# Attention with the value product in two halves of tokens, banks chosen from a table of durations, and maxima ordered by query block

## The diff under test

`pv` becomes two steps, one for each half of the queries (`c`). In layer 0 half 0 of block `k` is issued after head 2 of block `k` + 1 and half 1 after head 3; in layer 1 both come after head 3, as before. Each half is copied to `OT` and transposed by itself: half 0 from block 3 on, in the middle of its group. The maxima go through the query blocks in order, all heads of one together. At build time a model of the engines with a table of durations picks the bank of each score and maximum; the rotation is gone.

```diff
--- before
+++ after
-        COVER, PV_LAG = 13, (3, 3)
+        COVER = 13
+        PV_AT = (((1, 2), (1, 3)), ((1, 3), (1, 3)))
+        OTR_AT = (((7, 1), (4, 2)), ((6, 0), (3, 0)))
         def steps(L):
-            order = [(i, j) for j in range(4) for i in (1, 5, 0, 4, 3, 7, 2, 6)]
+            order = [(i, j) for i in range(TB) for j in range(4)]
             todo = []
             for g in range(1, NQ) if L == 0 else ():
@@ -478,19 +480,23 @@
             todo += [("msc", NQ - 1), ("ms", NQ - 1)] if L == 0 else []
             lead = 2 + COVER if L == 0 else 0
             seq, todo = todo[:lead], todo[lead:]
-            for g in range(NQ):
+            for g in range(NQ + 1):
                 for n in range(TB * 4):
                     k, j = n // 4, n % 4
-                    seq.append(("st", g, k, j))
-                    if j == PV_LAG[L] and (g or k):
-                        seq.append(("pv", g, k - 1) if k else ("pv", g - 1, TB - 1))
+                    if g < NQ:
+                        seq.append(("st", g, k, j))
                     while todo:
                         seq.append(todo.pop(0))
                         if seq[-1][0] == "max":
                             break
-                    if g and k == 4 and j == 2:
-                        seq += [("otr", g - 1, 0), ("otr", g - 1, 1)]
-            return seq + [("pv", NQ - 1, TB - 1), ("otr", NQ - 1, 0), ("otr", NQ - 1, 1)]
+                    for c, (late, at) in enumerate(PV_AT[L]):
+                        of = g * TB + k - late
+                        if j == at and 0 <= of < NQ * TB and (c or of % TB < 4):
+                            seq.append(("pv", of // TB, of % TB, c))
+                    for half in range(2):
+                        if (k, j) == OTR_AT[L][half] and 0 <= g - half < NQ:
+                            seq.append(("otr", g - half, half))
+            return seq
         STEPS = {L: steps(L) for L in range(2)}
...
-        bank, bank_free, last_reader, last_taken = {}, {}, {}, {}
-        def oldest(choices):
-            return min(choices, key=lambda banks: max(last_taken.get(k, -1) for k in banks))
+        bank, bank_free, last_reader = {}, {}, {}
+        class Forecast:
+            HOP, FREE = 0.17, 0.06
+            def __init__(self):
+                self.pe = self.act = self.dve = self.pool = self.rows = 0.0
+                self.free, self.done = {}, {}
+            def until(self, banks):
+                return max(self.free.get(k, 0.0) for k in banks)
+            def choose(self, choices):
+                now = [banks for banks in choices if len(banks) == 1 and self.until(banks) <= self.pe]
+                if now:
+                    return max(now, key=lambda banks: (self.free.get(banks[0] ^ 1, 0.0), self.until(banks)))
+                return min(choices, key=self.until)
+            def products(self, banks, cost, since=0.0):
+                self.pe = max(self.pe, self.until(banks), since) + cost
+                return self.pe + self.HOP
+            def read_by_act(self, banks, since, cost):
+                self.act = max(self.act, since) + cost
+                for k in banks:
+                    self.free[k] = self.act + self.FREE
+                return self.act + self.FREE
+            def read_by_dve(self, banks, since, cost):
+                self.dve = max(self.dve, since) + cost
+                for k in banks:
+                    self.free[k] = self.dve + self.FREE
+                return self.dve + self.FREE
+        def moving(w):
+            return 0.03 + 0.00043 * max(w, 100)
         def take(key, banks, reader, label):
             bank[key] = banks[0]
             waits = []
             for k in banks:
-                last_taken[k] = len(bank)
                 if k in last_reader and last_reader[k] not in waits:
                     waits.append(last_reader[k])
                 last_reader[k] = (reader, label)
...
+            plan = Forecast()
             for st in STEPS[L]:
                 key = (L, b) + st
                 narrow = [(k,) for k in (6, 7, 0, 1, 2, 3)]
                 wide = ((0, 1), (2, 3), (6, 7))
                 if st[0] == "max":
-                    for c in range(len(max_chunks(st[2]))):
+                    for c, (c0, w) in enumerate(max_chunks(st[2])):
                         max_mm.plan(key + (c,))
                         max_red.plan(key + (c,))
-                        take(key + (c,), oldest(narrow), max_red, key + (c,))
+                        banks = plan.choose(narrow)
+                        take(key + (c,), banks, max_red, key + (c,))
+                        ready = plan.products(banks, moving(w) + (0.09 if c0 + w == (st[2] + 1) * P else 0.0))
+                        plan.rows = plan.read_by_dve(banks, ready, 0.14 + 0.00107 * w)
                 elif st[0] == "msc":
+                    plan.done[st] = plan.read_by_dve((), plan.rows, 0.9)
                     ms_ready.plan((L, b, "ms", st[1]))
                 elif st[0] == "ms":
                     for what in (ms_tr, mt_ready):
                         what.plan(key)
                     m_out.plan(key, 16)
                     m_rows.plan(key, 64)
-                    take(key, oldest(narrow), mt_ready, key)
+                    banks = plan.choose(narrow)
+                    take(key, banks, mt_ready, key)
+                    ready = plan.products(banks, 0.29, plan.done[("msc", st[1])])
+                    plan.done[st] = plan.read_by_dve(banks, ready, 0.2) + 4.5
                 elif st[0] == "st":
                     st_done.plan(key)
                     reader = p_dve if on_vector(L, st) else p_act
                     reader.plan(key)
                     p_mask.plan(key)
-                    take(key, oldest(wide if st[2] < 4 else narrow), reader, key)
+                    _, g, k, j = st
+                    banks = plan.choose(wide if k < 4 else narrow)
+                    take(key, banks, reader, key)
+                    w = S - k * P
+                    ready = plan.products(banks, moving(w) if k >= 4 else moving(512) + moving(w - 512),
+                                          plan.done.get(("ms", g), 0.0))
+                    ready = max(ready, plan.done.get(("pv", (g * TB + k - 2) // TB, (k - 2) % TB, 1), 0.0))
+                    read = (plan.read_by_dve(banks, ready, 0.34 + 0.0018 * w) if on_vector(L, st) else
+                            plan.read_by_act(banks, ready, 0.17 + 0.00083 * w))
+                    plan.pool = max(plan.pool, read) + 0.3
+                    plan.done[st] = plan.pool + plan.FREE
                 elif st[0] == "pv":
                     pv_done.plan(key)
-                    if st[2] == TB - 1:
+                    _, g, k, c = st
+                    since = max(plan.done[("st", g, k, 3)], plan.done.get(("evac", g - 1, c), 0.0) if k == 0 else 0.0)
+                    plan.done[st] = plan.products((4,), 0.05 + 0.00205 * (512 * (c + 1) - max(k * P, 512 * c)), since)
+                    if k == 4 * c + 3:
                         o_evac.plan(key)
+                        plan.done[("evac", g, c)] = plan.read_by_act((), plan.done[st], 0.6)
                 elif st[0] == "otr":
                     o_tr.plan(key)
                     on_ready.plan(key)
-                    take(key, (6 + st[2],), on_ready, key)
+                    banks = (6 + st[2],)
+                    take(key, banks, on_ready, key)
+                    ready = plan.products(banks, 0.6, plan.done[("evac",) + st[1:]])
+                    plan.read_by_dve(banks, ready, 0.65)
             for t in range(TB):
                 on_tr.plan((L, b, t))
                 ont_hi.plan((L, b, t))
...
-                    if st[0] == "pv" and st[2] == TB - 1:
+                    if st[0] == "pv" and st[2] == 4 * st[3] + 3:
+                        _, g, k, c = st
                         pv_done.wait(act, key)
-                        if st[1] > 0:
-                            o_tr.wait(act, (L, b, "otr", st[1] - 1, 1))
-                        if key == (0, 0, "pv", 0, TB - 1):
+                        if g:
+                            o_tr.wait(act, (L, b, "otr", g - 1, c))
+                        if key == (0, 0, "pv", 0, 3, 0):
                             act.wait_ge(zeroed, 16 * ZEROINGS)
-                        act.activation(OT[:, :], PS[:, 4:6, :].rearrange("p a c -> p (a c)"),
-                                       ACT.Copy).then_inc(o_evac.sem, 1)
+                        act.activation(OT[:, 512 * c:512 * c + 512], PS[:, 4 + c, :], ACT.Copy).then_inc(o_evac.sem, 1)
...
                     elif st[0] == "pv":
-                        _, g, k = st
+                        _, g, k, c = st
                         p_mask.wait(pe, (L, b, "st", g, k, 3))
                         if k == 0 and g:
-                            o_evac.wait(pe, (L, b, "pv", g - 1, TB - 1))
-                        for c in range(2):
```

(26 more changed lines are left out.)

## The program it belongs to

```python
scores = einsum('bhqd,bhkd->bhqk', Q, K) / scale        # layer 0
attn = softmax(where(causal, scores, -inf))
out = einsum('bhqk,bhkd->bhqd', attn, V)
...
attn = where(mask, einsum('bqhd,bkhd->bhqk', q, k) ** 2, 0.0)   # layer 1
o = einsum('bhqk,bkhd->bqhd', attn, v)
z = attn.sum(-1)
o = o / (z + EPS)
```

## Where the time went without the edit

| | |
|---|---|
| time, median of 3 | 2181.28 us (2180.31 to 2185.84) |
| the profiled execution: time, span | 2178.64 us, 2177.0 us |
| granted TensorE clock, mean | 0.927 |
| busy: TensorE, VectorE, ScalarE, GpSimd | 85%, 59%, 29%, 25% |
| units of layer 0, from the timeline | 126 to 272 us; from about 380 us |
| units of layer 1, from the windows | 1083 to 1183 us; 1248 to 1350 us |

### Profiler output for the unedited kernel

How to read it: one execution, slowest core, us unless ns; L and a number is a source line. 1 busy time by engine, 2 the same in 40 slices (tenths; PEclk the granted TensorE clock), 3 DMA queues, 4 the chain that set the end, 5 groups by cost and what they waited for, 6 DMA issues and landing times. The chain is left out here.

```text
span 2177.0 us, 30416 instructions
## 1 busy us (share of the span) xinstructions
PE 1844.5 (85%) x9786; PEld 1360.9 (63%) x9786; DVE 1282.1 (59%) x3056; ACT 628.2 (29%) x1110; POOL 553.9 (25%) x831
## 2 busy tenths in 40 slices
PE   4788877888359999981698688699999999999998
PEld 3644465444349889970444344478878877887886
DVE  7776257663723333338355356777676667667677
ACT  2445532545322222225354364300010010001000
POOL 6212251223554636015033033311000101010100
PEclk8899988999579999995899899899999999999999
DMA  9100000001132422022830741000000000000001
GB/s 364 47 3 2 2 1 2 2 2 67 61 135 81 130 82 86 30 76 59 156 38 1 146 49 45 10 30 24 24 20 20 29 10 30 20 29 10 29 10 39
DMA packets 62357, 108.85 MB, mean 50 GB/s; under 512 B 7444, under 2 KB 41750, under 8 KB 61208
## 3 DMA queue, kind: packets, MB, share of 16 engines
q1 hardware_dynamic: 55992, 82.32, 14.5%
q0 software_dynamic: 6240, 24.91, 3.6%
HBM read 69.33 MB, written 37.88 MB: 49 GB/s over the span
## 5 line engine op out<-in xcount | busy, mean ns | idle before, releaser
L1722 DVE SCALAR_TENSOR_TENSOR AC<-PS,WP,AC 128x256 f32<-128x256 f32 x896 | 392.3, 479 | 201.3 <-PE PS L1789 195.7
L1789 PE MATMUL PS<-EH,XH 128*128 128x512 f32 x1024 | 410.0, 400 | 0.3
L1789 PE MATMUL PS<-EH,XL 128*128 128x512 f32 x1024 | 404.6, 395 | 0.0
L1789 PE MATMUL PS<-EL,XH 128*128 128x512 f32 x1024 | 404.4, 395 | 0.0
L1091 ACT ACTIVATE PR<-PS 128x1024 f32<-128x1024 f32 (+4 forms) x448 | 268.7, 655 | 280.9 <-PE PS L1959 225.5
L872 POOL TENSOR_SCALAR_AFFINE_SELECT PR<-PR 128x128 f32<-128x128 f32 x512 | 146.2, 292 | 486.0 <-ACT PR L1091 425.7
L1391 DVE TENSOR_REDUCE MP<-PS 128x1 f32<-128x512 f32 (+3 forms) x384 | 194.9, 551 | 93.0 <-PE PS L1835 69.5
L957 POOL TENSOR_TENSOR EL<-ER,EH 128x1024 fp32r<-128x1024 f32 x32 | 77.2, 2414 | 639.1 <-ACT EH L1187 639.1
L1789 PEld LDWEIGHTS PS<-EH,XH 128*128 128x128 f32 x1024 | 193.2, 189 | 45.5 <-DVE AC L1722 2.0
L1789 PEld LDWEIGHTS PS<-EH,XL 128*128 128x128 f32 x1024 | 193.1, 189 | 45.3
L1789 PEld LDWEIGHTS PS<-EL,XH 128*128 128x128 f32 x1024 | 193.3, 189 | 41.8
(11 more groups left out here) (313 smaller groups left out, 2829.8 us busy)
## 6 DMA issues: line engine op xcount, KB each, us to landing
slot_mem<-OT SPq DMA_DIRECT2D x68, 256.0 KB, 3.6
ER<-in_ew SPq DMA_DIRECT2D x64, 256.0 KB, 2.8
R<-in_w POOLq DMA_DIRECT2D x12, 896.0 KB, 5.0
qk_mem<-STGR SPq DMA_DIRECT2D x8, 1024.0 KB, 15.6
Q<-qk_mem SPq DMA_DIRECT2D x24, 256.0 KB, 10.4
RW<-in_w POOLq DMA_DIRECT2D x6, 896.0 KB, 5.7
XT<-slot_mem SPq DMA_DIRECT2D x39, 128.0 KB, 2.1
slot_mem<-YO SPq DMA_DIRECT2D x39, 128.0 KB, 1.7
```

Of the source, the lines that this page charges most:

```text
L1722: dve.scalar_tensor_tensor(out=acc, in0=PS[:, 2 + t % 4, e * D:(e + 1) * D], scalar=weights[:, t, e:e + 1], in1=acc, op0=ALU.mult, op1=ALU ...
L1789: ins = pe.matmul(out_, a, w, start=first and n == 0, stop=last and n == len(pairs) - 1, skip_group_check=True)
```

## On the chip

The edit saved 1.5% of the run time.

| | before | after |
|---|---|---|
| time, median | 2181.28 us (2179.3 to 2185.84) | 2148.89 us (2147.59 to 2149.72) |
| ratio, 95% interval | | 0.9852 (0.9838 to 0.9865) |
| profiled execution: time, span | 2178.64, 2177.0 us | 2149.52, 2147.9 us |

The kernel is 32 us faster. The two spans differ by 29.1 us, and all that follows on places is read from those two traces. A unit is taken here from the start of its first exponential or square on ScalarE to the start of its last copy to `OT`, both from ScalarE's timeline. A pass is one of its four groups of four heads, from the group's first exponential or square to that of the next, or to the last copy.

What follows compares the result with a forecast made beforehand. TensorE was taken to bound the four attention units, so removed waits shorten them. Savings of 5 us (tails), 11 (layer 0) and 6 (layer 1) sum to 22 us, from 2181.28 to 2159 us, range 2138 to 2178 us.

Steps and rivals of the forecast that it cites:

- Products held back by ScalarE's reading, layer 0: Layer 0 units: about half of TensorE's 10.4 us of waits for banks goes, 5.5 us in each of two units, 11 us.
- Layer 1: Layer 1 units: changed banks and copies, value product order kept, save perhaps 3 us of each unit, 6 us.
- The tail: End of each unit, copy to first transpose of quotients: shorter last copy and one division fewer, 1.2 us each, 5 us.
- The rival: Maxima of query block 7 hold VectorE 5.4 us; TensorE loses 5 us in six passes, 30 us, about 2189 us; slower: 0.11.

## Afterwards

### Why the prediction was right in its range, and where its terms were off

The time ended at 2148.9 us, inside the forecast 2138 to 2178 us, 10 us below the forecast 2159. The main cause is the one that was named: in layer 0 TensorE no longer waits for banks that ScalarE is still reading. In the first layer-0 unit these waits fell from 10.4 us to 0.6. With the old rotation of banks put back alone they were 9.5 us again and the two units of layer 0 grew by 17 us. The whole kernel then took 2159.8 us, only 10.9 more, because layer 1 is better off with the rotation. The forecast gain of 22 us was a sum of 5 for the tails, 11 for layer 0 and 6 for layer 1; the spans show 5.5, 23.6 and -2.8, and 3 outside of these. So two terms were far off, in opposite directions, and the total fell into the range partly by luck.

- **Products held back by ScalarE's reading, layer 0: right in mechanism, half its size.** The prediction took half of 10.4 us, 11 us for two units. They became 23.6 us shorter, 13.2 and 10.4; the difference of the two is the lower granted clock (0.96 and 0.93) that two passes of the first unit had before (a pass is one group of four heads). Taken back one at a time, the table is worth 17 us there, the order of the maxima 5.2, which the prediction counted only as a danger, and the split issue of the value product about 5; they overlap, so they do not add up exactly. The prediction knew who was waited for but not why: in the old kernel 22 of 64 two-bank scores of a unit took the pair that the score just before had filled, so score and exponential ran in turn. Other banks took these waits away nearly whole. The count of repeats is no price, though: with the rotation and the new order 36 scores repeat their pair and the waits are no longer than before, 9.5 us, and 1.7 of the 10.4 us lay in the last pass of the old kernel, in which no score repeats one. With the old rotation and only one rule more, that maxima may not break up two pairs, 13 of the 17 us came without any table of durations. The Trainium skill, page "Perfetto Trace Analysis", section "Matmuls" under "Optimizing Tensor Performance", says that independent products should rotate through different banks, so that emptying one overlaps with the products of the next. The trace agrees where the pairs alternate, four exponentials in one stretch of 3.78 us; it also shows that a rotation by age alone does not ensure it when results of one and two banks share it.
- **Layer 1: wrong in sign.** Bank choice was to give 6 us, taken from VectorE's 3.3 us of waits in a unit and from ScalarE's 4.5 without one of 3.2 at the start. The units became 2.8 us longer. The step that failed was to read waits of the same name as the same fault. Layer 1 has no maxima between its scores, and with the rotation none of its two-bank scores repeats a pair, so there was nothing of that kind to mend: in the first unit VectorE's waits stayed 3.3 us and ScalarE's went from 4.5 to 4.7. Against the old kernel the growth lies in the first pass of each unit, 1.7 and 1.5 us; the three others together did not grow. The transposes of half 0 now stand in it, which before came a pass later, and TensorE is busy 1.3 us longer there in the first unit, at a granted clock of 0.79 against 0.81; that they are the whole cause is not shown. The later passes could have become about 0.9 us shorter and did not: the table, which looks no step ahead, put the score before the transposes into the transposes' own bank. With the rotation in layer 1 alone these passes took 23.6 us in place of 24.5 and the kernel 2142.9 us, 6.0 less than the change.
- **The tail: right in size, in part by luck.** 1.2 us a unit were forecast for copying and dividing half of the queries early, 0.4 for the shorter copy and 0.8 for one division. The first unit's tail went from 3.43 to 2.18 us: 0.43 by the copy, 0.43 by four transposes fewer, which the forecast did not name, and 0.39 by the division. In layer 1 a part of it is work that moved into the unit.
- **The rival, maxima in block order starving TensorE for 5 us a pass: wrong in direction.** The new order helps: with the mixed order put back the units of layer 0 grew by 2.6 us each, with 3.1 us of waits of scores for VectorE in the first that are absent after the change, and the kernel took 2156.1 us. Eight long reductions in a row did not run TensorE out of banks, neither with the table nor, but for 0.2 us in the first unit, with the rotation. What is left of the rival stands behind the last maxima of a unit: there TensorE waits 1.9 us for VectorE's row maxima, against 1.4 with the mixed order, and then runs at a granted clock of 0.50 for 3 us; the third pass is 1.2 us longer than with the mixed order.
- **Not settled:** why the stretches outside the units became about 3 us shorter (of the 1.1 before the first exponential 0.9 went with the mixed order put back), what the copies by halves are worth by themselves, why the clock fell in the third pass, and which choices of the table are worth the 1.9 us a unit that it has over the pair rule.

### What to carry to other kernels

Where results of one and of two banks share a rotation, list the banks at build time and count how often a wide result takes the banks of the one just before it; a repeat makes producer and reader work in turn, and here a rule that keeps pairs whole brought 13 of 17 us. The count tells where to look and not what it costs. A greedy choice of buffers must know the fixed buffers of the steps that follow: where it does not, a plain rotation can be better, as it was in layer 1, if only by where it happened to stand. A wait's engine name in a list of waits does not tell its cause, so look at one such wait in the timeline, with the buffer it waits for, before pricing all of them. Compare passes at the same granted clock: in the kernel with both halves issued together the same third pass took 35.2 us at 1.00 in one unit and 36.7 at 0.95 in the other, as much as some of the effects looked for.

### What the runs showed of the hardware that was not expected

The score of 1024 queries shown above, which repeats its pair, costs ScalarE 0.82 us of standing still: 0.06 us to start the products after the reading ends, 0.73 us for two products of 512 columns, 0.04 us to start the next reading. With TensorE busy 127.7 of 143.3 us this was not visible as a low share of TensorE.

In the third pass of a unit of layer 0 TensorE waited 1.93 us after the change and then had a granted clock of 0.50, the level of 1.2 GHz, for 3 us: a value product took 1.68 us that took 1.05 in the kernel with the mixed order, at 1.00 behind a wait of 1.36 us. The length of the wait alone does not decide it: with both halves issued together a wait of 1.4 us there was followed by 1.00 in one unit and 0.50 in the other.
